# First attention of a four-layer kernel: scores of four head groups in one block, input normalised on GpSimd

### What does this kernel compute?

```python
x = x + tanh(g_xattn[0]) * _L0_xattn_ref(_layernorm(x), ctx_1024, ctx_1024, W_proj, b_proj)

def _L0_xattn_ref(q, k, v, W_proj, b_proj):
    ...                                     # split into 16 heads of 8
    scores = einsum('bhqd,bhkd->bhqk', qh, kh) / sqrt(HEAD)
    scores = where(abs(i - j) > WINDOW, -inf, scores)
    attn = softmax(scores, axis=-1)
    y = einsum('bhqk,bhkd->bhqd', attn, vh)
    return y.transpose(0, 2, 1, 3).reshape(B, T, D) @ W_proj.T + b_proj
```

### Which lines change?

All four head groups' scores are issued in one block per batch, after both halves of the batch before are shifted; the mask products of the first half, then those of the second half, follow it. The input's normalisation moves from VectorE to GpSimd. The product with the values writes bank 5 in place of bank 4. The lists of stages of TensorE, VectorE, GpSimd and ScalarE are put in another order with other lags.

```diff
-    def normalise(dve, dst, src, s, n):
-        wait(dve, sem.rstd, n)
-        return nc.vector.tensor_scalar(dst, src, mv[:, s, 0:1], rstd[:, s, 1:2], ALU.subtract, ALU.mult)
+    def normalise(engine, dst, src, s, n, unit=nc.vector):
+        wait(engine, sem.rstd, n)
+        return unit.tensor_scalar(dst, src, mv[:, s, 0:1], rstd[:, s, 1:2], ALU.subtract, ALU.mult)
...
+    PV = 1 if not project else 0
...
+            def all_scores(b, sl):
+                wait(pe, s.q, b + 1)
+                wait(pe, s.keys, b + 1)
+                wait(pe, s.shifted, b * 2)
+                if masked and b == 0:
+                    pe.wait_ge(s.masked, 2)
+                last = [nc.tensor.matmul(bank[:, g, :], qT[32 * g:32 * g + 32, sl, :],
+                                         kx[32 * g:32 * g + 32, sl, :, :].rearrange("p j t -> p (j t)"),
+                                         start=True, stop=not masked) for g in range(NG)][1::2]
+                for half in range(2):
+                    for g in (2 * half, 2 * half + 1) if masked else ():
+                        for near, far in ((0, WINDOW), (WINDOW, 0)):
+                            rows_ = slice(near, near + WINDOW)
+                            last[half] = nc.tensor.matmul(split(bank[rows_, g, :], T)[:, :, far:far + WINDOW],
+                                                          k.maskb[rows_, near:near + WINDOW],
+                                                          split(k.maskb[rows_, 128:], T)[:, :, far:far + WINDOW],
+                                                          start=False, stop=True)
+                    last[half].then_inc(s.scores, 1)
...
-                        if g == 0:
+                        if g == PV:
                             wait(pe, s.ots, b)
...
-                        last = nc.tensor.matmul(bank[32 * j:32 * j + 32, PT, g * T:(g + 1) * T], vpad[:, sl, h, :],
+                        last = nc.tensor.matmul(bank[32 * j:32 * j + 32, PT + PV, g * T:(g + 1) * T], vpad[:, sl, h, :],
...
-                 [(pv, 3), (in_T, 0), (busy, 0), (next_T, 5), (scores(2), 1), (busy, 1), (ranks, 6), (logits, 5), (probs(0), 2),
-                  (output_transpose, 3), (probs(2), 2), (out_T, 3), (scores(0), 0), (out, 3), (context, 0)])
+                 [(next_T, 5), (in_T, 0), (busy, 0), (pv, 3), (ranks, 6), (logits, 5), (probs(0), 2), (output_transpose, 3),
+                  (probs(2), 2), (out_T, 3), (out, 3), (all_scores, 0), (context, 0), (busy, 0), (busy, 0)])
...
-                 [(shift(1), 5), (stats_in, 0), (chosen, 9), (norm_out, 8), (add, 7), (maximum(0), 4),
-                  (stats_out, 7), (shift(0), 4), (placed, 9), (maximum(1), 4), (divide, 6), (norm_in, 1)])
+                 [(maximum(0), 4), (stats_out, 7), (shift(0), 4), (maximum(1), 4), (divide, 6), (shift(1), 4), (stats_in, 1),
+                  (chosen, 8), (norm_out, 7), (placed, 9), (add, 6)])
...
+            def norm_in(b, sl):
+                wait(pool, s.xTp, b - 1)
+                norm1(pool, xh[:, sl, :], at(k.x, b), sl, b + 1, nc.gpsimd).then_inc(s.xh, 1)
...
-                 [(dev_in, 0), (dev_out, 6), (bias, 4), (sent, 8), (spread_values, 2), (counted, 7),
-                  (spread_keys, 1), (ranking, 5)])
+                 [(spread_keys, 1), (dev_in, 0), (norm_in, 0), (dev_out, 5), (bias, 3), (spread_values, 2), (counted, 7),
+                  (ranking, 5), (sent, 8)])
...
-                nc.scalar.activation(ots, bank[:, PT, :], ACT.Copy).then_inc(s.ots, 1)
+                nc.scalar.activation(ots, bank[:, PT + PV, :], ACT.Copy).then_inc(s.ots, 1)
...
-                 [(logits, 6), (probs_out, 3), (out_T, 4), (exps, 2), (queries, 0), (next_T, 5), (outputs, 3), (context, 0)])
+                 [(exps, 2), (next_T, 5), (queries, 0), (outputs, 3), (logits, 5), (probs_out, 2), (out_T, 3), (context, 0)])
```

### Where does the old version spend its time?

One profiled execution on the slowest core, in us unless ns is written; L12 is line 12 of the kernel. 1 busy time (PEld: TensorE's weight loads), 2 busy tenths in 40 slices (PEclk: granted clock), 3 DMA queues, 4 the chain that ended last, 5 costly groups with the idle time before them and its releaser, 6 DMA issues. The chain is left out here.

```text
span 858.5 us, 21438 instructions
## 1 busy us (share of the span) xinstructions
PE 766.9 (89%) x6551; PEld 576.7 (67%) x6551; DVE 586.2 (68%) x1759; ACT 503.1 (59%) x1364; POOL 415.9 (48%) x736
## 2 busy tenths in 40 slices
PE   8999996899789999999978877999979778779991
PEld 3566664899557787787756763666659546559991
DVE  8799994244466888888666547999948736833434
ACT  3677773576247766766744633777764424346662
POOL 5457766000544466765444327666317713735541
PEclk9999997899999999999999986999999989989996
DMA  9999961332100001100003631011000223122215
GB/s 313 386 403 403 284 256 33 83 91 67 35 7 15 14 14 27 27 18 17 16 20 88 152 88 26 21 24 23 2 2 2 84 66 97 55 67 71 73 52 160
DMA packets 69998, 78.97 MB, mean 92 GB/s; under 512 B 13184, under 2 KB 59408, under 8 KB 69632
## 3 DMA queue, kind: packets, MB, share of 16 engines
q1 hardware_dynamic: 57392, 61.17, 22.4%
q0 software_dynamic: 6368, 13.38, 5.4%
q10 hardware_dynamic: 6128, 3.06, 1.3%
HBM read 31.61 MB, written 45.96 MB: 90 GB/s over the span
## 5 line engine op out<-in xcount | busy, mean ns | idle before, releaser
L341 POOL DMA_INDIRECT routed_region<-routed_lines,line_slots x96 | 95.9, 999 | 36.9 <-issue 25.1
L1499 PE MATMUL banks<-exps,work 128*128 128x128 f32 x718 | 105.5, 283 | 9.1 <-ACT exps L1559 7.4
L1499 PEld LDWEIGHTS banks<-exps,work 128*128 128x128 f32 x718 | 91.4, 194 | 14.4 <-ACT exps L1559 12.6
L864 ACT ACTIVATE probs_keymajor<-banks 128x512 f32<-128x512 f32 x128 | 69.6, 595 | 35.3 <-PE banks L639 35.3
L735 DVE TENSOR_REDUCE small<-banks 128x8 f32<-128x1024 f32 x64 | 77.4, 1210 | 3.2 <-PE banks L610 1.9
L279 POOL TENSOR_TENSOR small<-small,half_and_eps 128x1 f32<-128x1 f32 x128 | 73.8, 577 | 10.1
L603 PE MATMUL banks<-work 32*128 32x512 f32 x256 | 75.9, 670 | 2.9 <-DVE exps L744 2.4
L744 DVE TENSOR_TENSOR exps<-banks,small 128x1024 f32<-128x1024 f32 x64 | 77.7, 1213 | 0.3
L373 POOL DMA_INDIRECT late_results<-routed_region,line_slots x64 | 63.9, 998 | 24.8 <-issue 23.7
L639 PE MATMUL banks<-consts,exps 128*128 128x128 f32 x512 | 69.8, 280 | 1.5 <-ACT work L895 1.1
L639 PEld LDWEIGHTS banks<-consts,exps 128*128 128x128 f32 x512 | 57.0, 145 | 19.4 <-issue 13.0
(11 more groups left out here) (278 smaller groups left out, 1827.3 us busy)
## 6 DMA issues: line engine op xcount, KB each, us to landing
routed_region<-mid SPq DMA_DIRECT2D x52, 528.0 KB, 6.8
exps<-routed_region SPq DMA_DIRECT2D x125, 66.0 KB, 2.0
weights_f<-in_weights_f SPq DMA_DIRECT2D x1, 4096.0 KB, 17.7
routed_region<-work SPq DMA_DIRECT2D x63, 64.0 KB, 1.9
weights_f<-in_weights_f SPq DMA_DIRECT2D x3, 1024.0 KB, 12.1
shifted_rows<-work SPq DMA_DIRECT2D x16, 128.0 KB, 1.8
work<-expert_results SPq DMA_DIRECT2D x8, 256.0 KB, 4.9
routed_region<-routed_lines,line_slots POOLq DMA_INDIRECT x96, 2.4
```

What stands on the lines that cost most here:

```text
L341: nc.gpsimd.indirect_dma_start(k.regions[layer % 2], bass.IndirectOffsetOnAxis(k.slots[:, b, j:j + 1], 0), k.line[:, b % LINES, j, :], Non ...
L864: nc.scalar.activation(k.pT[:, g * 512:(g + 1) * 512], bank[:, PT + g % 2, :], ACT.Copy).then_inc(s.pT, 1)
L1499: last = nc.tensor.matmul(bank[:, 2 + m % 4, i * T:(i + 1) * T], tile.weights[:, m % COPIES, i * 128:(i + 1) * 128], tile.gotT[:, m % 2, : ...
```

### How long did it take before?

| | |
|---|---|
| time, median of 3 runs | 861.62 us (860.68 to 861.91) |
| the profiled execution's own time | 860.33 us |
| its span in the trace | 858.5 us |
| busy over the span: TensorE, VectorE, ScalarE, GpSimd | 766.9, 586.2, 503.1, 415.9 us |
| granted TensorE clock, mean | 0.952 of full speed |

### What was expected?

In the first attention, a ring of TensorE and ScalarE of 7.25 us a batch was to take over from VectorE's 7.42 us round. Saving 0.17 us a batch, 2.7 us in 16, it gave 858.9 us, between 854 and 864.

### Faster or slower?

New time over old: 1.0132, so slower.

| | before | changed |
|---|---|---|
| time, median | 861.77 us (859.21 to 865.58, 8 runs) | 873.64 us (870.59 to 875.53, 7 runs) |
| ratio, with 95% interval | 1 | 1.0132 (1.0109 to 1.0155) |
| profiled execution: time, span | 860.33, 858.5 us | 875.77, 874.0 us |
| last subtraction of the attention starts | 126.68 us | 129.68 us |
| last send of routed lines starts | 148.85 us | 156.31 us |

The first attention ends 7.5 us later: 3.0 us are there at the last subtraction, 4.5 us more are lost while the pipeline runs empty. In these two executions the code behind it, which the change leaves alone, takes another 8 us; by the medians, 11.9 us apart, it is about 4 us.

The account below looks back on a forecast made before the run.

Parts of the forecast that it names:

- go round in 7.16 us: First attention's steady round: VectorE, freed of the input's normalisation, takes 7.42 - 0.26 = 7.16 us a batch.
- a ring of TensorE and ScalarE: First attention's steady round: scores to copy of the turned output and back, 3.44 + 3.81 = 7.25 us, sets the round.
- the 7.42 us that it started from: VectorE's round before the change, read from second-half subtractions at 74.81 and, six batches later, 119.35.
- 0.17 us a batch, 2.7 us in 16: Gain forecast for the first attention's 16 batches: 7.42 - 7.25 = 0.17 us each, 2.7 us in all.
- four groups of scores overlap as two do: TensorE's scores in the first attention: four head groups overlap like two, saving one block of 1.06 us.
- The way to a slower kernel that was named: Scores overlap half as well: 0.5 us more makes the ring 7.75 us, kernel about 867 us; slower overall had chance 0.21.
- GpSimd, 21.35 of 30 us busy, has room for the normalisation: First attention's steady round: GpSimd, busy 21.35 of 30 us, can take over the input's normalisation from VectorE.
- Filling and draining the pipeline are dependency chains that I leave as they are: Start and end of the first attention's pipeline: taken as unchanged, with no time given for them.

### Why was the prediction wrong?

The forecast was 858.9 us, faster; the kernel took 873.64 us, 1.3% slower, outside the stated range of 854 to 864 us.

The main cause is in the first attention, whose last send came 7.5 us later (156.31 for 148.85 us), and there it is two orders of stages. One: the new list of GpSimd puts the spreading of the keys where VectorE compares for the one-hot picks, and VectorE stands still until GpSimd is done, 0.77 us for 0.17. Eight rounds of 7.83 us in place of 7.24 cost 4.8 us; 3.0 us of it stand at the last subtraction (129.68 for 126.68), as the other rounds are shorter than before. With that one stage moved behind the input's normalisation, the comparison took 0.20 us, the rounds 7.27 us, and the kernel 870.13 us, 0.82% above the kernel before in place of 1.32%. Two: the emptying of the pipeline grew by 4.5 us. With its order alone altered, and the rounds left at 7.83 us, the kernel took 869.60 us, 0.58% above. With both it took 867.98 us, 0.52% above, so more than half of the loss is given back. At the last send each alone gives 3.2 us and both together 5.4 us, not the sum.

- That VectorE, without the normalisation, could go round in 7.16 us, and that a ring of TensorE and ScalarE (scores, values' product, probabilities, copy of the turned output, output product) of 7.25 us would take over: the size came out, but with luck, and the path did not. With the keys spread later the rounds are 7.27 us, and VectorE, which then waits for no other engine, still sets them. 7.16 was too little because the 7.42 us that it started from was the mean of six rounds, the last three of which take no statistics of a new batch: the three full ones took 7.52 us each, and less 0.26 that is 7.26. So the ring did not take over; it is no longer than VectorE's round, and how much shorter no run shows. Its one piece that was read off beforehand, from the first probability transpose to the end of the copy of the turned output, was right: 68.31 + 0.28 - 65.14 = 3.45 us for 3.44. The ring sets the round once something is put into it: with the output's transpose moved behind the values' product (and the sends moved, too) the rounds were 7.90 us although the comparison was no longer held up, and VectorE waited for TensorE.
- "0.17 us a batch, 2.7 us in 16": even without the hold-up this did not come. With the keys spread later the last subtraction started at 126.83 us, for 126.68 in the kernel before, since batch 6 was reached 1.4 us later (60.93 for 59.52) and one hold-up of 1.15 us was left.
- That four groups of scores overlap as two do: right, 1.07 us for four. The way to a slower kernel that was named, four groups overlapping half as well, did not happen.
- "GpSimd, 21.35 of 30 us busy, has room for the normalisation": here the step failed. The share of busy time says that the work fits, not when it comes. The normalisation itself did no harm: with it on GpSimd and the keys spread behind it, the rounds were 7.27 us. With it back on VectorE and the keys left where the change put them, GpSimd was busy for only 20.57 of 30 us, and the rounds were still 7.78 us and the kernel took 873.01 us. The harm came from the spreading of the keys, which the new list had moved from near the end of GpSimd's round to its head. In the kernel before it fell on the tail of a subtraction, on two short instructions and on VectorE's second maximum, none with two SBUF inputs, and cost nothing: one of these, at 80.15, took 0.16 us within a spreading from 79.81 to 80.84.
- "Filling and draining the pipeline are dependency chains that I leave as they are": this failed too. The change set the output's transpose ahead of the values' product and put one batch more between GpSimd's deviation (the root for the normalisation of the output) and its sends of the routed lines, and both lists count most when there is no next batch to hide them. From the last subtraction to the last send became 26.6 us from 22.2. The 0.17 us by 16 batches that were forecast as a gain, 2.7 us, are less than this alone.
- The code behind the attention was left out of the sum. By the medians it took about 4 us longer in the changed kernel, and that goes with a lower granted clock: in the profiled executions 0.94 for 0.98 from 600 to 740 us. At equal mean clock, by an estimate from 87 runs, the kernel is about 7 us slower, which the first attention alone explains. What ties the clock to the change is open.

VectorE's hold-up has a rule behind it. The Trainium skill, "SBUF — State Buffer", section "SBUF: two separate sides", says that VectorE and GpSimd share one pair of SBUF ports, that a VectorE operation with two SBUF inputs and a GpSimd operation that reads SBUF exclude each other for the whole instruction, and that the one that starts later waits. The trace agrees: the comparison reads two SBUF tiles, and in the changed kernel it ended at 62.57 and the spreading at 62.53; in the version with the normalisation on VectorE at 86.98 and 86.95. In one round of the changed kernel the record of the comparison starts 0.07 us ahead of the spreading's (116.21 and 116.28), and it is the comparison that waits; who comes first is not to be read off records that close together.

### What carries over to other kernels?

When a stage of an engine's list is moved, look up what the other engines do at the new moment, not only whether the engine has time: list the VectorE instructions that read SBUF twice, and keep GpSimd's long SBUF instructions away from them. A list that is best in the steady rounds can be worse at the end, so price the last batch by itself, from the last full round to the first instruction of the next stage. And an instruction that suddenly takes four times as long and ends with another engine's may be a wait, although the profile counts it as busy; moving the other engine's instruction tells. When a round is read off as a mean, check that all its rounds do the same work.

### What did the runs show of the hardware?

- A VectorE comparison of 128x16 elements took 0.17 to 0.20 us alone and 0.76 to 1.16 us beside a GpSimd product of 128x512, in all eight cases of the changed kernel until 0.04 to 0.05 us behind that product's end. The profile counts the wait as busy time, so VectorE's 29.20 of 30 us looked like work.
- Products of 32 partitions and 512 columns for four groups, each on its own 32 partitions, took 1.07 us until the next stage's start, for two groups 1.06 us, at a granted clock of 1.00.
- The input's normalisation of 128x128 took 0.80 us on GpSimd and 0.35 us on VectorE, where the next instruction started after 0.26 us.
- The same kernel (the one before) took 857.86 to 870.08 us in 21 executions, with a mean granted clock from 0.954 down to 0.941; a difference of 2 us between kernels is within that and needs many runs.
